# Six attention and feed-forward layers: casts, norm refinement and normalisation placed on ScalarE and GpSimd, and attention times values in small tiles

### What does this kernel compute?

```
def attn_layer(x, Wqkv, qs, ksc, Wo):
    q, k, v = jnp.split(x @ Wqkv, 3, -1)          # 16 heads of 64
    q = l2norm(q) * qs
    k = l2norm(k) * ksc
    q = q * cos * scale + rotate_half(q) * sin * scale
    k = k * cos * inv + rotate_half(k) * sin * inv
    sim = jnp.einsum('bhwie,bhwje->bhwij', bq, bk2) * QK_SCALE
    attn = jax.nn.softmax(jnp.where(mask, -big, sim), -1)   # causal, 32 tokens
    return (attn @ v) @ Wo

def ffn_layer(x, g, bln, W1, b1, W2, b2):
    mu = x.mean(-1, keepdims=True)
    var = ((x - mu) ** 2).mean(-1, keepdims=True)
    xn = (x - mu) / jnp.sqrt(var + 1e-05) * g + bln
    a, gate = jnp.split(xn @ W1 + b1, 2, -1)
    return a * jax.nn.gelu(gate, approximate=False) @ W2 + b2

x1 = mixture_of_experts(x)                       # not touched here
for i in range(6):
    x1 = attn_layer(shift_tokens(x1), ...) + x1
    x1 = ffn_layer(shift_tokens(x1), ...) + x1
return x + x1
```

### What does the change do?

- The cast of the next tile's input and its low part (`shift_hi`, `shift_lo`) are done by ACT and POOL, not DVE. The cast is issued after the first square of the step, the low part at the head of POOL's step.
- The three fused DVE operations that refine the norms are four POOL operations of 128x32 elements, between the rotary additions and the multiplication by the norms. The guard against zero is a reduction over pairs.
- The feed-forward normalisation is split over POOL (times 1/deviation, and the low part) and ACT (scale and shift, and the cast); the parameters are taken by ACT.
- There is no `bd`. Attention times values is 64 matmuls of 32 rows by 64 columns on `pT`, written to the two banks that hold the scores, in two parts: after the transposes of chunk 2 and of chunk 3. One ACT copy takes the whole result. The scores wait for that copy. In DVE's step the transpose of the probabilities stands after chunk 1, for every j (before: for j = 3 after chunk 3).
- The second feed-forward product follows the output projection.

```diff
-                def attend(it, j):
+                def attend(it, j, f):
 
                     m = it * GT + j - 2
-                    pe.wait_ge(bd_done, known(m + 1))
-                    for f in range(2):
-                        b = x_ring.bank(("av", j, f))
-                        pe.wait_ge(x_free[b], x_ring.nth(("av", j, f), it) - 1)
-
-
+                    if f == 0:
+                        pe.wait_ge(pT_done, known(m + 1))
+                        pe.wait_ge(s_done, known(m + 1))
                         pe.wait_ge(const_loaded, 80)
-                        for i in range(4):
+                    else:
+                        pe.wait_ge(av_full, known(m * 4 + 2))
+
+                    for hp in range(HP):
+                        for o in range(2):
+                            t = slice(SEQ * (2 * f + o), SEQ * (2 * f + o + 1))
                             for odd in range(2):
-                                hh = 2 * (4 * f + i) + odd
+                                hh = 2 * hp + odd
+                                at = f * HP * SEQ + SEQ * hp
                                 last = nc.tensor.matmul(
-                                    psum[64 * odd:64 * odd + 64, X0 + b, i * P:(i + 1) * P],
-                                    v_sb[:, (j - 2) % 4, hh * HD:(hh + 1) * HD], bd[:, HP * odd + 4 * f + i, :],
+                                    psum[64 * odd:64 * odd + 64, S0 + o, at:at + SEQ],
+                                    v_sb[t, (j - 2) % 4, hh * HD:(hh + 1) * HD], pT[t, HP * odd + hp, :],
                                     start=True, stop=True)
-                        last.then_inc(x_full[b], 1)
+                            if hp == HP - 1:
+                                last.then_inc(av_full, 1)
 
...
                 def turn(it):
                     for j in range(GT):
-                        for c in range(6):
+                        for c in range(4):
                             if has_front(it):
                                 project(it, j, c)
-                            if c < 4 and has_cd(it, j):
+                            if has_cd(it, j):
                                 transpose_qk(it, j, c)
-                        if j == 2 and has_ffn(it):
-                            mean_x(it)
+                            if j == 2 and c == 3 and has_ffn(it):
+                                mean_x(it)
+                            if c >= 2 and has_ef(it, j):
+                                attend(it, j, c - 2)
+                        for c in (4, 5):
+                            if has_front(it):
+                                project(it, j, c)
                         if j == 3 and has_ffn(it):
                             ffn_up(it, j)
                         if has_cd(it, j):
                             score(it, j)
-                        if has_ef(it, j):
-                            attend(it, j)
-                        if j == 3 and has_ffn(it):
-                            ffn_down(it, j)
                         if j == 2 and has_ffn(it):
                             mean_square(it)
                         if has_ef(it, j):
                             project_out(it, j)
+                        if j == 3 and has_ffn(it):
+                            ffn_down(it, j)
 
...
-                def block_diagonal(it, j):
-
-                    m = it * GT + j - 2
-                    act.wait_ge(pT_done, known(m + 1))
-                    if isinstance(it, int) and m == 0:
-                        act.wait_ge(pads_zeroed, 1)
-                    for b in range(TB):
-                        t = slice(SEQ * b, SEQ * b + SEQ)
-                        last = nc.scalar.copy(bd[t, :, t], pT[t, :, :])
-                    last.then_inc(bd_done, 1)
-
...
+                def shift_hi(buf, n):
+                    nc.scalar.copy(samples(xs_hi[:, buf, :]), tile_of(n)[:, :, 0:SEQ]).then_inc(xs_hi_done, 1)
+
+                def next_shift(it, j):
+                    if j > 0 and has_ffn(it):
+                        key = ("down", 3, 0)
+                        act.wait_ge(a_free[a_ring.bank(key)], a_ring.nth(key, it - 1))
+                    shift_hi((j + 1) % 2, it * GT + j + 1)
+
+                def take_parameters(it):
+                    key = ("down", 3, 0)
+                    act.wait_ge(a_free[a_ring.bank(key)], a_ring.nth(key, it - 1))
+                    nc.scalar.copy(lp[:, :].unsqueeze(1),
+                                   par[:, bass.ds(layer_of(it - 1), 1), :]).then_inc(lp_done, 1)
+
+                def normalized(it):
+                    act.wait_ge(lp_done, it)
+                    act.wait_ge(xg_done, it)
+                    nc.scalar.activation(xn[:, :], xg[:, :], ACT.Identity, bias=lp[:, PB:PB + 1],
+                                         scale=lp[:, PG:PG + 1]).then_inc(xn_made, 1)
+                    act.wait_ge(xn_made, it)
+                    nc.scalar.copy(xn_hi[:, :], xn[:, :]).then_inc(xn_hi_done, 1)
+
                 def guess_norms(it, j):
 
                     n = it * GT + j
                     act.wait_ge(sums_done, known(n + 1))
                     nc.scalar.activation(lns[:, :], ssc[:, j % 2, :], ACT.Ln, scale=SS_SCALE).then_inc(act_norm, 1)
                     act.wait_ge(act_norm, known(n + 1))
-                    nc.scalar.activation(y0[:, j % 2, :], lns[:, :], ACT.Exp, scale=-0.5).then_inc(y0_done, 1)
-
-                def take_oT(it, j, halves):
-                    for f in halves:
-                        b = x_ring.bank(("av", j, f))
-                        act.wait_ge(x_full[b], x_ring.nth(("av", j, f), it))
-                        nc.scalar.copy(oT[:, 4 * f:4 * f + 4, :], psum[:, X0 + b, :].rearrange(
-                            "p (i t) -> p i t", t=TILE)).then_inc(x_free[b], 1)
+                    nc.scalar.activation(y0[:, j % 2, :], lns[:, :], ACT.Exp, bias=up[:, :],
+                                         scale=-0.5).then_inc(y0_done, 1)
+
+                def take_oT(it, j):
+                    m = it * GT + j - 2
+                    act.wait_ge(av_full, known(m * 4 + 4))
+                    nc.scalar.copy(oT[:, :, :].rearrange("p h (f o t) -> p o f h t", o=2, t=SEQ),
+                                   psum[:, S0:S0 + 2, :].rearrange("p o (f h t) -> p o f h t", f=2, t=SEQ)
+                                   ).then_inc(oT_done, 1)
+
+                def deviation(it):
+                    b = x_ring.bank(("var", 2, 0))
+                    act.wait_ge(x_full[b], x_ring.nth(("var", 2, 0), it))
+                    nc.scalar.activation(lnv[:, :], psum[:, X0 + b, :], ACT.Ln, bias=eps[:, :]).then_inc(x_free[b], 1)
+                    act.wait_ge(x_free[b], x_ring.nth(("var", 2, 0), it))
+                    nc.scalar.activation(rstd[:, :], lnv[:, :], ACT.Exp, scale=-0.5).then_inc(rstd_done, 1)
 
...
+                            if c == 0 and has_front(it):
+                                next_shift(it, j)
+                            if j == 2 and c == 0 and has_ffn(it):
+                                take_parameters(it)
                             if has_cd(it, j):
                                 take_qkT(it, j, c)
+                            if j == 3 and c == 0 and has_ffn(it):
+                                normalized(it)
                         if has_front(it):
                             square(it, j, 3)
-                        if j < 3 and has_ef(it, j):
-                            block_diagonal(it, j)
+                        if has_ef(it, j):
+                            take_oT(it, j)
                         if has_front(it):
-                            values(it, j)
+                            values(it, j, 4)
+                            values(it, j, 5)
...
+                def shift_lo(buf, n):
+                    pool.wait_ge(xs_hi_done, known(n + 1))
+                    nc.gpsimd.tensor_tensor(samples(xs_lo[:, buf, :]), tile_of(n)[:, :, 0:SEQ],
+                                            samples(xs_hi[:, buf, :].bitcast(F32)), ALU.subtract).then_inc(xs_ready, 1)
+
+                def refine_norms(it, j):
+
+                    n = it * GT + j
+                    pool.wait_ge(y0_done, known(n + 1))
+                    nc.gpsimd.tensor_tensor(nt_a[:, :], y0[:, j % 2, :], y0[:, j % 2, :], ALU.mult).then_inc(pool_norm, 1)
+                    pool.wait_ge(pool_norm, known(n * 3 + 1))
+                    nc.gpsimd.tensor_tensor(nt_b[:, :], nt_a[:, :], ssc[:, j % 2, :], ALU.mult).then_inc(pool_norm, 1)
+                    pool.wait_ge(pool_norm, known(n * 3 + 2))
+                    nc.gpsimd.tensor_tensor(nt_c[:, :], three[:, :], nt_b[:, :], ALU.subtract).then_inc(pool_norm, 1)
+                    pool.wait_ge(pool_norm, known(n * 3 + 3))
+                    nc.gpsimd.tensor_tensor(rn[:, j % 2, :], nt_c[:, :], y0[:, j % 2, :], ALU.mult).then_inc(rn_done, 1)
+
+                def divide_deviation(it):
+                    pool.wait_ge(rstd_done, it)
```

(110 more changed lines are left out.)

56 lines of the change are left out of this document (12 added, 44 removed).

### What did one profiled run look like?

How to read it: one execution, slowest core, us unless ns; L and a number is a source line. 1 busy time by engine, 2 the same in 40 slices (tenths; PEclk the granted TensorE clock), 3 DMA queues, 4 the chain that set the end, 5 groups by cost and what they waited for, 6 DMA issues and landing times. The chain is left out here.

```text
span 3504.5 us, 110995 instructions
## 1 busy us (share of the span) xinstructions
PE 3051.1 (87%) x43488; PEld 2356.3 (67%) x43488; DVE 3090.2 (88%) x5343; ACT 2367.5 (68%) x4346; POOL 2023.4 (58%) x1429
## 2 busy tenths in 40 slices
PE   8999788888888888888888888888888888888886
PEld 6777566666666666666666666666666666666664
DVE  6666898999998999999999989989989999999995
ACT  4444576776776776777767777767767777677774
POOL 2222565665665665666656666666666666666662
PEclk9999799999999999999999999999999999999998
DMA  3000000000000000000000000000000000000000
GB/s 107 0 0 0 23 1 2 1 1 2 31 1 2 1 1 1 31 0 1 1 1 1 31 1 1 1 1 7 25 1 1 2 1 7 4 1 1 2 1 25
DMA packets 8836, 28.23 MB, mean 8 GB/s; under 512 B 1310, under 2 KB 3100, under 8 KB 7708
## 3 DMA queue, kind: packets, MB, share of 16 engines
q1 hardware_dynamic: 8172, 24.23, 2.0%
q10 hardware_dynamic: 432, 0.26, 0.0%
HBM read 22.39 MB, written 2.10 MB: 7 GB/s over the span
## 5 line engine op out<-in xcount | busy, mean ns | idle before, releaser
L983 POOL TENSOR_TENSOR rcos<-rcos,rsin 128x512 f32<-128x512 f32 x768 | 987.8, 1308 | 736.2 <-DVE rsin L1059 736.2
L1002 POOL TENSOR_TENSOR rcos<-rcos,rn 128x1024 f32<-128x1024 f32 x384 | 748.0, 1969 | 311.2 <-DVE rn L1087 311.2
L860 ACT ACTIVATE sq<-psum 128x512 f32<-128x512 f32 x768 | 458.8, 597 | 266.8 <-PE psum L698 238.2
L1059 DVE TENSOR_TENSOR rcos<-psum,tab 128x512 f32<-128x512 f32 x768 | 524.0, 682 | 93.2 <-ACT sq L860 88.5
L696 PE MATMUL psum<-wqkv_hi,xs_hi 128*128 128x512 f32 x1152 | 542.3, 471 | 55.8 <-issue 40.8
L711 PE MATMUL psum<-ident_sb,rcos 128*128 128x128 f32 x3072 | 473.5, 277 | 111.0 <-DVE x L1114 80.4
L711 PEld LDWEIGHTS psum<-ident_sb,rcos 128*128 128x128 f32 x3072 | 373.8, 141 | 260.8 <-DVE x L1114 103.2
L1059 DVE TENSOR_TENSOR rsin<-psum,tab 128x512 f32<-128x512 f32 x768 | 521.9, 680 | 0.0
L749 PE MATMUL psum<-bd,v_sb 128*64 128x128 f32 x6144 | 393.3, 278 | 118.8 <-ACT bd L870 101.8
L870 ACT COPY bd<-pT 32x512 f32<-32x512 f32 x768 | 470.9, 613 | 13.3 <-DVE pT L1048 6.0
L765 PEld LDWEIGHTS psum<-oT,wout_sb 128*128 128x128 f32 x3072 | 362.6, 192 | 166.9 <-ACT oT L902 145.1
(11 more groups left out here) (115 smaller groups left out, 5341.2 us busy)
## 6 DMA issues: line engine op xcount, KB each, us to landing
wqkv_sb<-wqkv_dram SPq DMA_DIRECT2D x6, 1536.0 KB, 7.5
wout_sb<-wout_dram SPq DMA_DIRECT2D x6, 512.0 KB, 3.8
out_dram<-xin SPq DMA_DIRECT2D x8, 256.0 KB, 2.0
w_sb<-w_dram SPq DMA_DIRECT2D x6, 341.0 KB, 7.7
xin<-xT_in_dram SPq DMA_DIRECT2D x1, 1792.0 KB, 9.8
w_raw<-wi_dram SPq DMA_DIRECT2D x5, 256.0 KB, 2.6
w_raw<-wo_dram SPq DMA_DIRECT2D x5, 256.0 KB, 2.9
w_sb<-w_dram SPq DMA_DIRECT2D x6, 128.0 KB
```

The source lines that it names most:

```text
L860: nc.scalar.activation(sq[:, c, :], psum[:, b, :], ACT.Square).then_inc(sq_done, 1)
L983: last = nc.gpsimd.tensor_tensor(c[:, :, own], c[:, :, own], s[:, :, other], ALU.add)
L1002: nc.gpsimd.tensor_tensor(t, t, rn[:, j % 2, HEADS * qk:HEADS * (qk + 1)].unsqueeze(2).to_broadcast([P, HEADS, HD]), ALU.mult).then_inc(re ...
L1059: last = nc.vector.tensor_tensor(dst.rearrange("p (h e) -> p h e", e=HD), src, tab[:, t:t + 1, :].to_broadcast([P, 8, HD]), ALU.mult)
```

### What were the times without the change?

| | before |
|---|---|
| time, median of 3 runs | 3515.28 us (3515.05 to 3520.2) |
| profiled execution: time, span | 3506.28 us, 3504.5 us |
| mean granted PE clock | 0.989 |
| PE busy | 3051.1 us (87%) |
| DVE busy | 3090.2 us (88%) |
| ACT busy | 2367.5 us (68%) |
| POOL busy | 2023.4 us (58%) |
| DVE busy from 1500 to 1940 us | 406.41 of 440 us |
| one rotary product (L1059), mean | 682 ns (rcos), 680 ns (rsin) |
| block-diagonal copies (L870) | 470.9 us, 613 ns each |
| cast of a tile's input (L1024), 1500 to 1940 us | 645 ns each |
| cast of the normalised group (L1131), same stretch | 2009 ns each |
| attention times values (L749) in one tile | 32 matmuls, 1.97 us |

### What was expected?

DVE bounds each step, with a POOL loop of 13.24 us as tight; lengthened to 13.8 to 14.5, with step 3's loss and the turn-end gain, a 65 us turn grows about 0.8, 48 turns by 40: 3555 us, between 3430 and 3650.

### Faster or slower?

The edit cost 16.0% of the run time.

The changed kernel takes 4078.06 us (median of 4 runs, 4072.48 to 4094.03) against 3517.74 us for the kernel before on the same chip: ratio 1.160, 95% interval 1.158 to 1.162. It is slower, far beyond the forecast range.

The account below looks back on a forecast made before the run.

Parts of the forecast that it names:

- DVE limits the kernel before, and a loop through POOL is just as tight.: Inside a turn: DVE, hardly idle, limits each step before; the chain between tiles' k additions on POOL is as tight, 13.24 us.
- The attention half in the loop makes it 13.8 to 14.5 us.: Loop between tiles' k additions: attention's first half stands ahead of chunk 3 on PE; 13.8 to 14.5 us against 13.24.
- The four small POOL operations: Refinement of the norms on POOL, inside the loop: about 0.2 us each, 0.8 to 1.0 us in all.
- ACT's stop in step 3 costs 0.7 us.: In step 3 ACT stops after chunk 0 for the normalised group: about 0.7 us lost.
- 1 to 2 us are gained at the turn's end.: Around the turn's end, where PE limits, 1.97 us of attention and its wait for copies leave the path: 1 to 2 gained.
- The clock: PE's granted clock: the prediction has no term for a change in it.
- the way to a faster kernel, at 3430 us: Small POOL operations cost half the estimate, attention runs at the scores' rate, loop under 13 us: 3430 us; faster 0.36.

### Why was the prediction wrong?

The direction was as forecast, and so was the loop; its size was not, and the fall of PE's clock was not in the forecast at all: 3555 us with at most 3650 was predicted, 4078 us was measured. The main cause is the place of the first half of attention times values in PE's order. It waits for DVE's transpose of the probabilities and stands ahead of the projection of chunk 3 (the second half of k), which the next tile's rotary additions on POOL need. This closed a loop from one tile's additions of k to the next tile's of 15.0 us at full clock (13.24 before), left PE idle 1.1 to 1.6 us in three of the four tiles of a turn and 4.17 us in the fourth (step 3), and those waits took the PE clock from 0.989 to 0.86. With this one block moved behind chunk 3's transposes the kernel took 3637.6 us, 440 of the 560 us lost.

Step by step (a turn is four tiles, steps 0 to 3; a distance is the time from one tile's additions of k on POOL to the next tile's):

- "DVE limits the kernel before, and a loop through POOL is just as tight." It held. With DVE relieved by the moved casts, refinement and normalisation alone the kernel took 3505.7 us, 0.3% less than before, and the loop stayed at 13.29 us.
- "The attention half in the loop makes it 13.8 to 14.5 us." Right in kind, too small: 15.02 us in a tile at full clock, medians of 14.9 (from step 0 to 1) and 14.7 us (from 1 to 2) over the few tiles at full clock, 16.2 and 16.0 over all. The work of one loop was mis-sized in two places. The four small POOL operations were estimated at 0.8 to 1.0 us and take 1.31 us from the first to the start of the norms (1809.48 to 1810.79), as each is 0.24 to 0.25 us with some 0.08 us ahead of the next. And the sum had no term for a wait ahead of the transpose, only about 0.5 us for all waits together: the probabilities were done at 1815.57 and the transpose began at 1816.23, 0.66 us later, behind DVE's rotary products of chunks 0 and 1. The attention half took 1.13 us, inside the 0.65 to 1.3 given.
- "ACT's stop in step 3 costs 0.7 us." This term had no row behind it, and the stop costs several times as much. From step 2 to 3 the distance grew by 3.4 us (16.66 to 20.04), in part at the lower clock; with PE's waits filled it was 18.78 us at full clock, 2.1 more than before. With the attention already behind chunk 3, taking the normalised group one chunk later brought 206 us more, 3637.6 to 3431.7 us. That is 4.1 us a turn, the clock's part included. The stop holds up the squares, the copies of the transposed chunks, and through DVE the transpose that attention waits for.
- "1 to 2 us are gained at the turn's end." 3 us were lost: 20.74 us grew to 23.70 us. The block that left the path there (1.97 us) came back ahead of chunk 3, and part of this stretch ran at 1.2 GHz in every turn. The gain itself is real, and was covered: with attention behind chunk 3 and the normalised group one chunk later the distance was 19.48 us at full clock, 1.2 less than before.
- The clock was not in the sum at all (a term put at nothing, without a reason), and that is the step that failed most clearly. The prediction counted PE's new waits as idle time alone. A product behind such a wait takes longer: the 64 records of half an attention block 1.93 us against 1.13 us. In the few tiles at full clock the two steps of the loop together lost 2.3 us, where 1.2 to 2.4 were forecast (in part by luck: the loop was longer than forecast, but so was one of the two distances before, 14.03 us and not 13.24); over all tiles they lost 4.9 us. With the waits filled by products that nobody reads, clock 0.97, the changed kernel took 3893.7 us: about 184 us or more, a third of the loss, were the clock. The two parts overlap with the 440 us of the move, which removed the waits and the clock's fall together.
- As the way to a faster kernel, at 3430 us, the prediction named cheaper POOL operations and attention at the rate of the scores. It was neither: what turned the loss into a gain of 2.5% (3431.7 us) was the order of two blocks (attention behind chunk 3's transposes on PE, the normalised group one chunk later on ACT), with the same operations. That the two times agree is chance.

What is left open: how the 560 us divide exactly between loop and clock, since the filled kernel paid something for its filling, and since one of its four runs had a mean clock of 0.923 and was no slower (3894.0 us). That the longer program (9.42 MB of instruction reads against 3.67) costs something at its stalls on "issue" was not measured by itself; it does not stand in the way of 3431.7 us.

### What carries over to other kernels?

Before a block is moved earlier on an engine that works in program order, list what it waits for and what stands behind it: if a result behind it feeds the next round of that wait, the move closes a loop, and its length is the new period whatever the engines' busy shares are. Count a recurring wait on PE twice, once as idle time and once as the slower products behind it. Relief of the busiest engine is worth only the distance to the next loop (here 0.3% by itself, 2.5% once the two blocks had been moved), so find that loop first.

### What did the runs show of the hardware?

- More work made the kernel faster: 9 to 30 unused 128x256 bf16 products a step raised the granted clock from 0.86 to 0.97 and took 184 us off (4078.1 to 3893.7).
- Small tiles run densely, and do not by themselves lower the clock: 64 records of 32 rows by 64 columns in 1.13 us (18 ns each) and 128 of 64 rows by 32 columns in 1.29 us (10 ns each), with the clock at 0.962 once most of the waits were gone. The Trainium skill ("TensorE: Matmul & The Clock Gate", "Part 1: The HAM clock gate") gives about 25 ns as the least distance between the starts of two matmuls. These records, which go to tiles side by side in the array, are closer on the mean, and the measurement decides.
- For the attention of one tile the block-diagonal form was no slower for PE: 32 records on `bd` took 1.97 us, the 128 small records 2 x 1.13 = 2.26 us. What the small form saves is ACT's copies.
- Small operations on DVE were not all of one length: the guard as a reduction over 128x64 takes 220 ns every time, where the operation with a scalar on 128x32 had a mean of 580 ns from 1500 to 1940 us and took 0.23 to 0.31 us in half of the tiles and 0.85 to 0.98 us in the other half; the cast of a tile's input takes 290 ns on ACT and took a mean of 645 ns on DVE, 0.21 us in some tiles and about 1 us in others. The runs show the numbers, not their cause.
